# The first token mixture of a two-layer model: each token computed by its own expert only, in sorted tiles

**Profiler page.** One profiled execution on the slowest core, in us unless ns is written; L12 is line 12 of the kernel. 1 busy time (PEld: TensorE's weight loads), 2 busy tenths in 40 slices (PEclk: granted clock), 3 DMA queues, 4 the chain that ended last, 5 costly groups with the idle time before them and its releaser, 6 DMA issues.

```text
span 1726.7 us, 38570 instructions
## 1 busy us (share of the span) xinstructions
PE 1414.3 (82%) x15922; PEld 944.9 (55%) x15922; DVE 893.0 (52%) x1516; ACT 734.6 (43%) x1451; POOL 60.4 (3%) x145
## 2 busy tenths in 40 slices
PE   8998546888778870777779889999998889879978
PEld 3443225667567760656668744444574556657733
DVE  2223989788778957878233232212231344443356
ACT  4444974333323310666655424344333344334535
POOL 1000000000000020000001000000011000000100
PEclk9999758888788875889889889999999899989979
DMA  1210000111111124322200011120000000000023
GB/s 50 99 43 5 14 0 7 45 45 45 44 45 38 36 60 119 98 59 70 73 26 1 12 50 74 37 73 36 13 1 1 7 13 12 9 12 7 1 106 134
DMA packets 71165, 69.79 MB, mean 40 GB/s; under 512 B 55491, under 2 KB 62019, under 8 KB 66163
## 3 DMA queue, kind: packets, MB, share of 16 engines
q1 hardware_dynamic: 70930, 67.62, 12.4%
q0 software_dynamic: 96, 0.16, 0.0%
HBM read 51.75 MB, written 16.02 MB: 39 GB/s over the span
## 4 chain that ended last, share of the span: by engine, by line
PE 60%; DVE 11%; issue 8%; ACT 5%; DMA 1%; ACTq 1%; POOL 0%; SPq 0%; DVEq 0%; POOLq 0%
PE banks L283 8%; PE banks L275 8%; PE banks L767 6%; PE banks L805 4%; PE banks L741 4%; PE banks L1569 3%; PE banks L1574 3%; DVE arena L2120 3%; PE banks L1579 3%; PE banks L2018 2%; PE banks L1988 2%; ACT arena L1470 2%; PE banks L1394 2%; PE banks L1851 2%; PE banks L1376 2%
## 5 line engine op out<-in xcount | busy, mean ns | idle before, releaser
L283 PE MATMUL banks<-arena 128*128 128x512 f32 x480 | 222.8, 601 | 15.6 <-DVE arena L336 12.1
L275 PE MATMUL banks<-arena 128*128 128x512 f32 x480 | 224.8, 608 | 7.1 <-DMA arena<-in_x 7.1
L315 ACT ACTIVATE arena<-banks,arena 128x512 f32<-128x512 f32 x208 | 142.0, 687 | 194.7 <-PE banks L275 193.7
L336 DVE SCALAR_TENSOR_TENSOR arena<-banks,arena 128x512 f32<-128x512 f32 x80 | 58.2, 727 | 268.4 <-PE banks L283 245.0
L283 PEld LDWEIGHTS banks<-arena 128*128 128x128 f32 x480 | 91.4, 193 | 136.1 <-issue 106.5
L275 PEld LDWEIGHTS banks<-arena 128*128 128x128 f32 x480 | 93.2, 195 | 123.4 <-issue 115.0
L2055 ACT ACTIVATE arena<-banks 128x512 f32<-128x512 f32 x128 | 75.6, 597 | 137.1 <-PE banks L1988 80.9
L767 PEld LDWEIGHTS banks<-value_weights_by_tap,arena 128*128 128x128 f32 x1024 | 121.9, 197 | 12.0 <-issue 11.9
L917 DVE SCALAR_TENSOR_TENSOR arena<-banks,qkv_weights,arena 128x496 f32<-128x496 f32 (+2 forms) x192 | 122.7, 709 | 7.6 <-ACT arena L854 7.6
L767 PE MATMUL banks<-value_weights_by_tap,arena 128*128 128x128 f32 x1024 | 121.9, 280 | 0.0
L805 PE MATMUL banks<-arena 128*32 128x32 f32 x6144 | 78.9, 216 | 52.2 <-issue 36.1
(11 more groups left out here) (258 smaller groups left out, 2272.4 us busy)
## 6 DMA issues: line engine op xcount, KB each, us to landing
values<-arena SPq DMA_DIRECT2D x8, 1024.0 KB, 5.5
arena<-values SPq DMA_DIRECT2D x8, 1024.0 KB, 6.1
arena<-moe_a_gate SPq DMA_DIRECT2D x8, 1024.0 KB, 5.8
arena<-moe_b_gate SPq DMA_DIRECT2D x8, 1024.0 KB, 4.9
arena<-in_moe_a_w SPq DMA_DIRECT2D x8, 514.5 KB, 3.6
arena<-mix_gate SPq DMA_DIRECT2D x4, 1024.0 KB, 6.3
arena<-in_mix_w SPq DMA_DIRECT2D x5, 514.5 KB, 3.8
reads<-arena SPq DMA_DIRECT2D x8, 256.0 KB, 2.3
```

The lines of the kernel that those rows point to most:

```text
L275: pe.matmul(bank[(k * 4 * C + n * C + c) % 4][:, :], wgt[s][:, c * P:(c + 1) * P], tile_of(src, n), start=True, stop=True).then_inc(s_h, 1)
L283: mm = pe.matmul(bank[4 + n % 2][:, :], wgt[s][:, m.w2 + c * P:m.w2 + (c + 1) * P], hid[n % 2][:, c, :], start=(c == 0), stop=(c == C - 1))
L315: act.activation(dst, src_bank, hidden_act, bias=wgt[s][:, m.b1 + c:m.b1 + c + 1]).then_inc(s_a, 1)
L336: dve.scalar_tensor_tensor(out=tmp[n % 2], in0=bank[4 + n % 2][:, :], scalar=b2, in1=tile_of(spr[s], n), op0=ALU.add, op1=ALU.mult).then_i ...
```

**Old kernel.**

| | us |
|---|---|
| median of three runs | 1729.8 |
| lowest and highest | 1728.14, 1731.05 |
| the profiled execution, and its span | 1728.43, 1726.7 |
| TensorE busy | 1414.3 (82%) |
| VectorE busy | 893.0 (52%) |
| ScalarE busy | 734.6 (43%) |
| GpSimd busy | 60.4 (3%) |

**Computes.**

```python
# L0_cond2: LSTM over the 32 steps, h and c are (64, 128)
xW = jnp.einsum('ntd,dg->ntg', x, Wx) + b
a = xw_t + prev_h @ Wh
...
# L0_ffn: 8 experts, 128 -> 512 -> 128, one expert per token
ms = jnp.mean(x * x, axis=-1, keepdims=True)
xn = x * jax.lax.rsqrt(ms + EPS) * rms_w
logits = jnp.einsum('btd,ed->bte', xn, gate_w)
scores = jax.nn.softmax(logits, axis=-1)
top1_idx = jnp.argmax(scores, axis=-1)
top1_score = jnp.max(scores, axis=-1)
for e in range(E):
    h = jax.nn.silu(jnp.einsum('btd,df->btf', xn, W1[e]) + b1[e])
    ye = jnp.einsum('btf,fd->btd', h, W2[e]) + b2[e]
    out = jnp.where((top1_idx == e)[..., None], ye, out)
return out * top1_score[..., None]
# the blocks
x = x + L0_attn(L0_cond(x, cond), ...)
x = x + L0_ffn(L0_cond2(x, cond), ...)     # LSTM, then the mixture that changes
x = x + L1_attn(L1_cond(x, cond), ...)     # GRU, then attention
x = x + L1_ffn(L1_cond2(x, cond), ...)     # LSTM, then the second mixture (top 2 of 8)
```

**Patch.** Only for the first token mixture (L0_ffn), the tokens are sorted by their expert into 23 tiles of 128 rows (16 groups of tokens plus 7 for padding), and each tile goes through its own expert alone. During the LSTM, TensorE turns each finished pair of steps (128 tokens) into token rows with the gate logits beside them, and VectorE copies them out. After the LSTM, VectorE counts the place of each token in 22 small steps, GpSimd writes the 16 groups of rows to DRAM by 16 indirect DMAs, and the tiles are read back in order. For each tile TensorE makes one transpose, four up and four down matmuls of 128x128; the offset of the tile's weights is read into a register of TensorE, ScalarE and VectorE, and VectorE copies the up weights to a fixed place. The results are stored, fetched back by 16 indirect DMAs, multiplied by their score on TensorE and added to the residual pair by pair: two pairs ahead of the GRU, the rest during it. Hidden states of both LSTMs and the GRU are kept by step, so that GpSimd's copies fall away; the second token mixture adds to the residual through a strided view. Many semaphores are merged.

```diff
-MOE_A = Moe("moe_a", 8, 4, True, False, MIX)
-MOE_B = Moe("moe_b", 8, 1, False, False, MOE_A)
+MOE_B = Moe("moe_b", 8, 1, False, False, MIX)
+EXPERTS_A = 8
+CHUNKS_A = 4
+UP, DOWN, B1, B2 = 0, CHUNKS_A * P, 2 * CHUNKS_A * P, 2 * CHUNKS_A * P + CHUNKS_A
+WIDTH_A = B2 + 1
+ROUTED = GROUPS + EXPERTS_A - 1
+BATCH = 4
+BATCHES = -(-ROUTED // BATCH)
...
+            def total_of(n):
+                if not by_step:
+                    return tile_of(acc, n)
+                return acc.rearrange("p (b t) -> p t b", t=T)[:, 8 * n:8 * n + 8, :]
...
                         dve.wait_ge(s_c, u + 1)
-                        dve.tensor_tensor(tile_of(acc, n), tile_of(acc, n), tmp[n % 2],
+                        dve.tensor_tensor(total_of(n), total_of(n), like_total(tmp[n % 2]),
...
+        def lstm(use, w_dram, hs, start, work_free, pair_done=None):
...
+            def gate_pair(gate, q):
+                at = 2 * B if gate == O else 0
+                return bank[3 * (q % 2) + (1, 0, 2, 2)[gate]][:, at:at + 2 * B]
...
+            def hidden_of(t):
+                return hs[:, t * B:(t + 1) * B]
...
                     dve.tensor_tensor(gc[1 - p][:, B:2 * B], prod[p][:, 0:B], prod[p][:, B:2 * B],
                                       ALU.add).then_inc(s_c, 1)
+                    if pair_done and p == 0 and t > 0:
+                        pair_done["vector"](dve, t // 2 - 1)
                     dve.wait_ge(s_so, u + 1)
                     dve.wait_ge(s_tc, u + 1)
-                    wait(dve, s_hs, u - 1)
-                    dve.tensor_tensor(h_ring[p], sig[p][:, 2 * B:3 * B], tanh_c[p], ALU.mult).then_inc(s_h, 1)
+                    dve.tensor_tensor(hidden_of(t), sig[p][:, 2 * B:3 * B], tanh_c[p], ALU.mult).then_inc(s_h, 1)
+                if pair_done:
+                    pair_done["vector"](dve, T // 2 - 1)
...
+                def keep_clock():
+                    pe.matmul(bank[7][:, 0:TILE - 2 * B], ident[:, :], residual[:, 0:TILE - 2 * B], start=True, stop=True,
                               skip_group_check=True)
...
                         coming = (F, I) if t % 2 == 0 else (G, O)
-                        keep_clock(coming[0], q + 1)
+                        keep_clock()
                         for gate in coming:
                             inputs(gate, q + 1)
-            @stage("gpsimd")
...
-            def _(pool):
-                for semaphore, value in start:
-                    pool.wait_ge(semaphore, value)
-                for t in range(T):
-                    pool.wait_ge(s_h, t + T0 + 1)
-                    pool.tensor_copy(batch_first(hs)[:, :, t:t + 1], h_ring[t % 2].unsqueeze(2)).then_inc(s_hs, 1)
...
-        load_first_experts(MOE_A, (15, 16), a["moe_a_w"], (s_merged, 4))
-        E8 = 8
-        route = tok(21)[:, 0:7 * P].rearrange("p (k n) -> p k n", k=7)
+                    if pair_done and t % 2 == 0 and t > 0:
+                        pair_done["tensor"](pe, q - 1)
+                if pair_done:
+                    pe.wait_ge(s_h, T0 + T)
+                    pair_done["tensor"](pe, T // 2 - 1)
...
+        def rows_of_pair(pe, q):
+            wait(pe, s_rdve, q)
+            if q == 0:
+                pe.wait_ge(s_rpool, POOL_CONST)
+            mm = pe.matmul(bank[6][:, 0:P + E8], states[:, q * P:(q + 1) * P], to_rows, start=True, stop=True,
+                           skip_group_check=True)
+            if q >= 1:
+                mm = square_sums_of_pair(pe, q - 1)
+            mm.then_inc(s_rpe, 1)
+        def square_sums_of_pair(pe, q):
+            pe.wait_ge(s_rpool, POOL_CONST + q + 1)
+            return pe.matmul(bank[6][:, P + E8:ROW], squares_a[q % 2], ones[:, 0:1], start=True, stop=True,
+                             skip_group_check=True)
+        def keep_rows_of_pair(dve, q):
+            width = ROW if q >= 1 else P + E8
+            dve.wait_ge(s_rpe, q + 1)
+            dve.tensor_copy(rows[:, q, 0:width], bank[6][:, 0:width]).then_inc(s_rdve, 1)
...
+        @stage("sync")
+        def _(sp):
+            sp.wait_ge(s_merged, 4)
+            sp.dma_start(expert_w.rearrange("p (e w) -> p e w", e=E8), a["moe_a_w"].rearrange("e p w -> p e w")).then_inc(s_wa, 16)
+            sp.wait_ge(s_rpool, POOL_CONST)
+            sp.dma_start(scratch["moe_a_in"].rearrange("(i p) f -> p i f", p=P),
+                         zeros.unsqueeze(1).to_broadcast([P, ROUTED, P])).then_inc(s_wa, 16)
...
+            pool.wait_ge(s_wa, 32)
+            for g in range(GROUPS):
+                pool.indirect_dma_start(scratch["moe_a_in"], bass.IndirectOffsetOnAxis(place_index[:, g:g + 1], 0),
+                                        rows[:, g, 0:P], None).then_inc(s_scat, 16)
+            pool.wait_ge(s_rdve, SCORES)
+            for g in range(GROUPS):
+                pool.tensor_tensor(score_diag[:, g, :], ident[:, :], score[:, g:g + 1].to_broadcast([P, P]),
+                                   ALU.mult).then_inc(s_rpool, 1)
+            pool.wait_ge(s_yst, 16 * BATCHES)
+            for g in range(GROUPS):
+                if g >= 2:
+                    pool.wait_ge(s_own[g % 2], 16 * (g // 2))
+                pool.indirect_dma_start(own_out[:, g, :], None, scratch["moe_a_out"],
+                                        bass.IndirectOffsetOnAxis(place_index[:, g:g + 1], 0)).then_inc(s_own[g % 2], 16)
...
+            act.activation(row_scale_a, ln_square, ACT.Exp, scale=-0.5).then_inc(s_ract, 1)
+            act.wait_ge(s_ract, 2)
+            for g in range(GROUPS):
+                act.activation(rows[:, g, 0:P], rows[:, g, 0:P], ACT.Copy, scale=row_scale_a[:, g:g + 1]).then_inc(s_ract, 1)
+            act.wait_ge(s_rdve, ROWS + 3)
+            act.activation(by_group(2), by_group(1), ACT.Exp).then_inc(s_ract, 1)
...
+            for i in range(ROUTED):
+                at = act.value_load(weights_at[0:1, i:i + 1], min_val=0, max_val=(E8 - 1) * WIDTH_A)
+                act.wait_ge(s_up, i + 1)
+                wait(act, s_yp, i - 1)
+                for c in range(CHUNKS_A):
+                    act.activation(hidden_a[:, i % 2, c, :], bank[2 + i % 2][:, c * P:(c + 1) * P], ACT.Silu,
+                                   bias=expert_w[:, ds(at + (B1 + c), 1)]).then_inc(s_ha, 1)
...
+            def transposes(b):
...
+                wait(pe, s_xc, b - 1)
+                for i in range(BATCH * b, min(BATCH * b + BATCH, ROUTED)):
+                    mm = pe.matmul(bank[b % 2][:, i % BATCH * P:(i % BATCH + 1) * P], sorted_in[:, i, :], ident[:, :],
+                                   start=True, stop=True, skip_group_check=True)
+                mm.then_inc(s_xt, 1)
+            def up(i):
+                pe.wait_ge(s_xc, i // BATCH + 1)
+                pe.wait_ge(s_w1, i + 1)
+                for c in range(CHUNKS_A):
+                    mm = pe.matmul(bank[2 + i % 2][:, c * P:(c + 1) * P], staged[i % 3][:, c * P:(c + 1) * P],
+                                   by_feature[:, i * P:(i + 1) * P], start=True, stop=True, skip_group_check=True)
+                mm.then_inc(s_up, 1)
+            def down(i, at):
+                if i % BATCH == 0:
+                    wait(pe, s_yc, i - BATCH)
+                for c in range(CHUNKS_A):
+                    pe.wait_ge(s_ha, CHUNKS_A * i + c + 1)
+                    mm = pe.matmul(bank[4 + i // BATCH % 2][:, i % BATCH * P:(i % BATCH + 1) * P], hidden_a[:, i % 2, c, :],
+                                   expert_w[:, ds(at + (DOWN + c * P), P)], start=(c == 0), stop=(c == CHUNKS_A - 1),
+                                   skip_group_check=True)
+                mm.then_inc(s_yp, 1)
+            pe.wait_ge(s_rdve, TILE_WEIGHTS)
+            transposes(0)
+            up(0)
+            for i in range(ROUTED):
+                if i % BATCH == 1 and i // BATCH + 1 < BATCHES:
+                    transposes(i // BATCH + 1)
+                at = pe.value_load(weights_at[0:1, i:i + 1], min_val=0, max_val=(E8 - 1) * WIDTH_A)
+                if i + 1 < ROUTED:
+                    up(i + 1)
+                down(i, at)
...
+            step(dve.tensor_tensor(by_group(0), rows[:, 0:GROUPS, P:P + E8].rearrange("p g e -> p e g"), for_experts(row_scale_a),
+                                   ALU.mult))
+            step(dve.tensor_reduce(top_logit, over_experts(by_group(0)), AX.X, ALU.max))
+            step(dve.tensor_tensor(by_group(1), by_group(0), for_experts(top_logit), ALU.subtract))
...
+                                          op0=ALU.add, op1=ALU.is_equal))
+            assert n == ONE_HOT
...
+                src, back = padded[k % 2], 1 << k
+                step(dve.tensor_tensor(padded[1 - k % 2][:, :, GROUPS:2 * GROUPS], src[:, :, GROUPS:2 * GROUPS],
+                                       src[:, :, GROUPS - back:2 * GROUPS - back], ALU.add))
+            running, count = padded[0][:, :, GROUPS:2 * GROUPS], padded[0][:, :, 2 * GROUPS - 1:2 * GROUPS]
...
+            def inputs(b):
+                dve.wait_ge(s_xt, b + 1)
```

(119 more changed lines are left out.)

383 lines of the change are left out of this document (217 added, 166 removed).

**After the run.** New time over old: 0.938, so faster.

The changed kernel takes 1622.5 us (median of four runs, 1619.6 to 1626.5) against 1730.4 us (1728.1 to 1732.1) of the kernel before in the same comparison. The ratio is 0.938, with a 95% interval of 0.936 to 0.941: 107.9 us less. The forecast was 1627 us. The profiled execution has a span of 1624.5 us, 102.2 us under that of before.

A forecast was written before the change was run, and what follows sets the result against it. TensorE was taken as the limit where the change acts: 254.9 us between LSTM and GRU become 128, 127 less; 24 given back leaves 103 us saved, so 1627 us, range 1588 to 1672 us.

The forecast's parts named there:

- The prediction's ground: Between LSTM and GRU: TensorE is the limit, and the change replaces all 254.9 us, nearly all of it TensorE time.
- 24 given back: LSTM and GRU: +18 us for the LSTM's 15 pairs and about +6 us for the GRU, against 127 us gained.
- The tiles, forecast at 3.4 us each and 78 us: 23 tiles: nine 128x128 matmuls at 280 to 393 ns each, plus register reads and waits for ScalarE.
- Last rows and places: Ahead of the tiles: about 2 us to finish the last rows, about 10 us for 22 small VectorE steps with semaphores.
- The indirect stores: Ahead of the tiles: 16 stores, serial on GpSimd, each estimated at twice a plain issue of 601 ns, 21 us.
- the landing and the first tile: After the indirect stores: landing, loading back and filling the first tile, 9 us.
- The last store, first fetches and sums: After the tiles, ahead of the GRU: the last store, the first two fetches and sums, 8 us.
- The first LSTM, forecast at +18 us: LSTM: every second step's hidden state is delayed about 1.2 us, for each of 15 pairs.
- The forecast mechanism: LSTM: hidden state stands behind a row copy awaiting filler and two matmuls: 0.7 us matmuls, 0.3 us copy, then the product.
- The GRU, forecast at +6 us: GRU: one matmul more a pair on a full TensorE, about +6 us.
- The strided sums I take as free: Second mixture: its strided sums were taken to cost nothing.
- The way to the other side: Mixture: serial tiles at 7 us (+83 us), stores at 3 us (+27 us), about 1737 us; chance of slower 0.02.

**Why the prediction came true, and where its terms missed.**

**The main cause is the multiplications left out.** Before, each of 2048 tokens went through 8 experts, 16,384 token-expert products; now 23 tiles of 128 rows make 2,944. The stretch between LSTM and GRU fell from 254.7 to 107.4 us, and TensorE's busy time in it from 244.6 to 60.6 us. With each tile's matmuls made six times (17,664 products) and all the rest of the change in place, the kernel took 1813.4 us; so it is not the norm, the gate loads or the sums that made the difference. The price of a product hardly changed: four matmuls of 512 columns took 3.43 us before and four of 128 columns take 0.89 now, 4% more for each column. At these prices the products were about 220 of the 255 us and are 41 of the 107 (an estimate from these rows); what stands around them grew from about 35 to 66 us. The prediction's ground, that TensorE was the limit there and that all of this stretch is replaced, was right.

**Removed, added and net.** The forecast was 255 us replaced by 128, 24 given back, 103 saved: 1627 us. Measured were 255 replaced by 107, 39 given back and 108 saved by the medians (102 by the two profiled executions, of which that of the changed kernel spent 6 us more on the same work ahead of the first LSTM). Two errors of about the same size, 20 us too much for the mixture and 15 too little for the rest, cancelled. That the total is nearer than its parts is luck.

**The tiles, forecast at 3.4 us each and 78 us, took 59.6 us.** This term was mis-sized. It came from nine matmuls at 280 to 393 ns, the duration of one record in the profile. But every float32 matmul leaves two records, and records overlap: those of 128 columns last 275 ns and start 0.112 us apart. So four matmuls take 0.89 us in the chain, 0.223 us each, and nine take 2.0 us. The 393 ns are those of a group that reads its columns with a stride, which the tiles do not do. Waits on ScalarE, allowed for in the estimate, are not in the chain of a full group. What is there besides TensorE is VectorE: its four output additions start 0.75 us apart where each takes 0.29, since a register is read ahead of each. With these reads left out they start 0.21 us apart, and four tiles took 8.04 us in place of 9.38.

**The steps around the tiles were sized well.** Last rows and places were put at 12 us and took 11.6. The indirect stores were put at 21 us, although 16 at twice 0.6 us are 19.2: they are issued every 1.27 us (0.97 for each, 0.30 between), 20.4 us from the start of the first to the end of the last. They, the landing and the first tile were put at 30 us and took 27.6. The last store, first fetches and sums were put at 8 us and took 8.6. The estimate for an indirect store, twice the 0.6 us of a plain issue, was a guess that held. The Trainium skill's page "DMA: Bandwidth & Descriptors" (section on SWDGE vs HWDGE vs iDMA) says that for DMAs issued from GpSimd a core of GpSimd computes the descriptors in software. The trace agrees in that each issue keeps GpSimd for 0.97 us; the landing, 2.2 us after an issue starts, does not delay the next one.

**The first LSTM, forecast at +18 us, took +21.2 us, and not for the forecast reason alone.** The forecast mechanism is real: the hidden state of every second step stood behind the row copy, and that behind the step's filler. Such a step takes 3.55 us where it took 2.41, 1.14 us more, against 1.2 forecast. With the copy moved behind the hidden state the kernel took 1610.4 us and the LSTM 9.4 us less. The row and square-sum matmuls, part of the forecast, remain: 0.35 us for each of 15 pairs of steps, 5.3 us. Some 6 us are left, and to them belongs something that was not seen: G and O gates now share a PSUM bank, so ScalarE's tanh of G waits for the O matmuls too, and a step without rows goes from 2.41 to 2.71 us. How much that wait costs in this LSTM was not measured by itself; in the second it was.

**The second LSTM was not in the sum and costs 9.3 us.** It has no row copies, so the prediction left it out, although the diff moves its wait as well. With one bank for each gate again and the tanh not waiting for O, it fell from 91.2 to 80.8 us and the kernel took 1610.2 us; with own banks and the wait kept it stayed at 91 us, and the kernel took 1617.7 us. So the wait is the cost, not the banks. It also shows that a step which TensorE seemed to fill had hardly any room: without the wait a step's hidden state was ready 0.13 us ahead of the next matmul, and the wait delayed the state by more than that. The Trainium skill's page "PSUM — Partial Sum Buffer" (section Terms) says that two engines on one bank and quadrant at once are an error, reads included; that is why the wait goes with the sharing. No run here shows the collision itself.

**The GRU, forecast at +6 us, took +3.3 us** for one 128x128 matmul in 14 of 16 pairs; again about 0.22 us is what such a matmul adds to a full TensorE, and not 0.39.

**"The strided sums I take as free" was wrong in kind and nearly right in time.** Each addition to the residual in the second mixture went from 692 to 1154 ns on VectorE (32 of them, 14.8 us more busy), but the stretch that holds them grew by only 1.5 us. The GRU's output matmuls, which now read the states in strides of 256 bytes, went from 3.7 to 7.1 us for four (records of 592 and 1036 ns), and these stood on the path; with a GpSimd copy of 0.3 us gone there, the stretch grew by 3.1 us. This was not in the forecast at all. No run undid the strided views alone, so that the stride is the cause rests on the same operation of the same shape before and after. The Trainium skill's page "SBUF — State Buffer" (in the section on the DMA port swizzle) has it that accesses crossing to a new 16-byte line each time pay a penalty. Both pairs of durations agree: 592 and 1036 ns, 692 and 1154 ns.

The way to the other side, 7 us for each tile with serial register reads and 3 us for each indirect store, did not come: a register read put 0.46 us between two additions, a store cost 1.27 us, and a tile took 2.6 us in all (59.6 us for 23).

**What to carry to other kernels.**

Sorting tokens by expert is worth it where the matmuls are the limit: here 5.6 times fewer products paid for 48 us of routing, stores and fetches, in which TensorE was busy for under 10. Price a matmul on a full TensorE by the distance between starts in the chain of waits, not by the duration of a record, and count how many records one matmul leaves. And look at every loop that shares a helper with the change: a PSUM bank or a buffer saved for one use can bring a wait to all of them, and on a recurrence each such wait is multiplied by the number of steps.

**What the runs showed of the hardware.**

- Every float32 matmul leaves two records in these traces. Back-to-back matmuls of 128x128 start every 0.223 us at a granted clock of 1.00 (records of 275 ns, 0.112 us apart), and those of 512 columns every 0.858 us (records of 592 ns, 0.429 us apart). So 128-wide tiles cost 4% more for each column.
- A register read on VectorE put 0.46 us between two additions (starts 0.75 us apart, 0.29 us busy); without it they started 0.21 us apart.
- GpSimd issued indirect DMAs of 128 rows of 512 bytes every 1.27 us for the stores; each landed 2.2 us after its issue began.
- While TensorE waited for stores and loads its granted clock was 0.50 (1.2 GHz); the first 16 records of up matmuls after that, still at 0.50, took 3.78 us where 16 take 1.79 at full clock.
- Reading every 64th float32 as a matmul's moving operand took 1036 ns a record for 512 columns (7.14 us for four matmuls), against 592 for contiguous ones (3.71 us for four); adding into every 32nd float32 took 1154 ns on VectorE for 512 columns, against 692.
